# Moving twelve of 32 leaf additions of a block to two accumulating DMAs

## The chip, the cores and the metric

The kernel runs on one core of a Trainium2 chip. The metric is the time of the device for one execution, in microseconds (us). The kernel before has a median of 1343.75 us over three runs (1343.56 to 1353.91). The engines are TensorE (PE in the rows, PEld for its weight loads), VectorE (DVE), ScalarE (ACT), GpSimd (POOL) and the SP queue, which only issues transfers.

## The reference

1024 samples each look up 39 rows of 16 numbers in 39 tables. On these a compressed interaction network of three layers runs, and on its sums a small multilayer network:

```python
e = jnp.stack([tbl_0[ids[:, 0]], ...], axis=1)          # 1024 x 39 x 16
for idx, s in enumerate([128, 128, 128]):
    w = weights[idx].reshape(39, fk, s)
    out = jnp.einsum('bid,bjd,ijs->bsd', x0, xk, w) + biases[idx][None, :, None]
    outs.append(out); xk = out
z = jnp.sum(jnp.concatenate(outs[1:], axis=1), axis=-1)  # 1024 x 256
h = jnp.maximum(jnp.concatenate([z, dense_ctx], 1) @ W_top1 + b_top1, 0.0)
h = jnp.maximum(h @ W_top2 + b_top2, 0.0)
y = h @ W_top3
```

The part that matters here is the second layer: for each point (a sample and one of its 16 dimensions) the products of x1 with 39 weight blocks of 128 x 128, each scaled by x0 of its field and summed over the 39 fields, plus the bias.

## The kernel before, in words

The 16,384 points are worked through in blocks of 128 points. Four blocks (c = 0 to 3) form a quad of 512 points, 32 quads (q) in all. Quads run in pairs (par = 0 or 1), eight quads form a segment. Each engine has its own program, written out by hand in a fixed order; the order between engines is set by semaphores alone. A quad is 40 slots, ten field groups (n) for each of its four blocks.

**TensorE** (lines 288 to 433). In each slot `post` (lines 318 to 320) makes the products of up to four fields, 128 x 512, in three matmuls into one of five PSUM banks, bank n mod 5. The split of the values into a high part `vh` and a low part `vl` gives the three. Before it writes a bank it waits until the group that had the bank five slots ago is scaled: `act_scaled` for the groups 0, 1, 2, 3, 5, 6, 7 and 8, `dve_scaled` for the groups 4 and 9. Slot 0 of a quad also waits for `vh_ready` and `vl_ready`. Between the slots stand the first layer of the next quad (`layer0`, line 302, after slots 1, 6, 11, 16, 21, 26 and 31), the transposes of x (line 294, after slot 5), the product `gram` of the second layer's result y with x (line 328, after slots 3, 8, 13 and 18, for the quad before) and, in one quad of eight, the third layer (`layer2`, line 339).

**ScalarE** scales the eight ACT groups, field by field, out of PSUM into leaves of the tile `m` (line 464, 31 instructions a block). `m` has two halves of 32 leaves of 128 numbers a partition, used by blocks in turn. Group 0 of a block first waits until the block two before, which had the same half, is summed (`summed`). Between slots ScalarE also makes x (line 449, after slot 6), `vh` (line 454, after slot 32) and keeps the gram results (line 471, after slots 4, 9, 14 and 19).

**VectorE** scales groups 4 and 9 and adds them onto leaves that ScalarE has written: group 4 onto the leaves of group 2 (8 to 11), group 9 onto those of group 7 (24 to 27) (line 574, four instructions each). Leaf 31 holds the bias. Then it sums the 32 leaves in five steps (`add`, line 593): 16 onto 16, 8 onto 8, 4 onto 4, 2 onto 2, and the last into `y`. The steps of a block run while the next block is being worked on: steps 0 to 2 ahead of that block's group 4, steps 3 and 4 behind it. Between stand the products of field pairs for the first layer (`product`, line 557, seven a quad), `diagonal` (line 601, in c = 2) and `split_v`, which makes `vl` for the next quad (line 563, in c = 3).

**GpSimd** looks up the table rows with 11 indirect DMAs a quad (`lookups`, line 270), two quads ahead. It copies their indices first (line 282) and waits for the stores of the quad that had the buffer. It does nothing else.

**SP** stores the looked-up rows to DRAM in turned order (`store`, line 202), and loads from there x (line 212), `fields` (line 216) and the seven pair tiles (line 220), each as soon as the tile that it overwrites has been used.

After the last quad the five steps of the last block, the last grams, the third layer of the last segment and the multilayer network follow.

Of the kernel before, what the change touches and what calls it, by code (L numbers as in the profile page):

```python
# [7 lines left out]
ALU = mybir.AluOpType  # L8
# [12 lines left out]
QBLOCKS = 4  # L21
QPOINTS = QBLOCKS * P
QUADS = POINTS // QPOINTS
# [11 lines left out]
LOOKUPS = -(-QSAMPLES // PARTS)  # L35
# [6 lines left out]
ACT_GROUPS = (0, 1, 2, 3, 5, 6, 7, 8)  # L42
BANKS = 5
RING = BANKS - 1
NA, ND = len(ACT_GROUPS), len(DVE_GROUPS)
SLOTS = QBLOCKS * GROUPS

LEAVES = 32
STEPS = 5  # L50
ONTO = {4: 2, 9: 7}
STORED = 16 * PARTS
# [13 lines left out]
def bass_dlrm_cin_tower(nc, t):  # L66

    with ExitStack() as ctx:
# [6 lines left out]
        def sem(name):  # L75
            return ctx.enter_context(nc.semaphore(name))
# [3 lines left out]
        idx = sb("idx", [LROWS, QUADS * LOOKUPS], I32)  # L80
        idx_raw = sb("idx_raw", [LROWS, QUADS * LOOKUPS], I32)
        idx_now = sb("idx_now", [LROWS, 2, LOOKUPS], I32)
        base = sb("base", [LROWS, 1])
        looked = sb("looked", [LROWS, 2, LOOKUPS, D])
# [15 lines left out]
        m = sb("m", [P, 2, LEAVES, S])  # L100
        y = sb("y", [P, QBLOCKS, S])
# [34 lines left out]
        idx_staged = sem("idx_staged")  # L136
        lookups_begun = sem("lookups_begun")
# [4 lines left out]
        looked_up = [sem(f"looked_up{i}") for i in range(2)]  # L142
        xt_stored = sem("xt_stored")
# [10 lines left out]
        t_ready = sem("t_ready")  # L154
        act_scaled = sem("act_scaled")
        dve_scaled = sem("dve_scaled")
        summed = sem("summed")
        xd_ready = sem("xd_ready")
        g_made = sem("g_made")
# [102 lines left out]

        @block.gpsimd
        def _(pool):
            pool.wait_ge(idx_ready, 1)

            def lookups(par, rows):

                for n in range(LOOKUPS):
                    nc.gpsimd.indirect_dma_start(  # L270
                        out=looked[:, par, n, :], out_offset=None, in_=t["tables"],
                        in_offset=bass.IndirectOffsetOnAxis(ap=rows[:, n:n + 1], axis=0),
                    ).then_inc(looked_up[par], 16)

            for q in range(2):
                lookups(q, idx[:, q * LOOKUPS:(q + 1) * LOOKUPS])

            with pool.Fori(1, QUADS // 2) as j:
                for par in range(2):
                    q = 2 * j + par  # L280
                    pool.wait_ge(looked_up[par], j * (16 * LOOKUPS))
                    nc.gpsimd.tensor_copy(idx_now[:, par, :], idx[:, bass.ds(q * LOOKUPS, LOOKUPS)]).then_inc(idx_staged, 1)
                    pool.wait_ge(xt_stored, (q - 1) * STORED)
                    pool.wait_ge(idx_staged, q - 1)
                    pool.sem_inc(lookups_begun, 1)
                    lookups(par, idx_now[:, par, :])

        @block.tensor
        def _(pe):
# [65 lines left out]
            def quad(q, par, seg=None, n=2, last=False):  # L355

                for at in range(SLOTS):
                    if at == TURN_X_AT and not last:
# [179 lines left out]
        @block.vector  # L538
        def _(dve):
            nc.vector.memset(x[:, :, :, F:FX], 1.0).then_inc(x_one, 1)  # L540

            dve.wait_ge(idx_in, 32)
            nc.vector.tensor_copy(idx_f, idx_raw[:]).then_inc(prep, 1)
            dve.wait_ge(prep, 1)
            nc.vector.tensor_scalar(idx[:], idx_f, base[:, 0:1], None, ALU.add).then_inc(idx_ready, 1)

            dve.wait_ge(w0_in, 32)
            nc.vector.tensor_tensor(w0[:], w0[:], w0t[:], ALU.add).then_inc(w0_ready, 1)

            dve.wait_ge(w1h_ready, 1)  # L550
            nc.vector.tensor_tensor(w1l[:], w1raw, w1h[:].bitcast(F32), ALU.subtract).then_inc(w1l_ready, 1)

            def product(q, par, tile):

                dve.wait_ge(fields_in, (q + 1) * 16)
                dve.wait_ge(pairs_in[tile], (q + 1) * 16)
                nc.vector.tensor_tensor(pairs[0:ROWS, tile, :], pairs[0:ROWS, tile, :], fields[:, par, :],  # L557
                                        ALU.mult).then_inc(pairs_ready, 1)

            def split_v(q, par):  # L560

                dve.wait_ge(vh_ready, q + 1)
                nc.vector.scalar_tensor_tensor(vl[:, par, :], pv[:, :], b0[:, 0:1], vh[:, par, :].bitcast(F32),  # L563
                                               ALU.add, ALU.subtract).then_inc(vl_ready, 1)

            def scale(q, par, c, n):

                b = q * QBLOCKS + c
                dve.wait_ge(x_ready, q + 1)
                dve.wait_ge(act_scaled, b * NA + ACT_GROUPS.index(ONTO[n]) + 1 + RING)  # L570
                dve.wait_ge(t_ready, b * GROUPS + n + 1)
                for k, (i, onto) in enumerate(zip(FIELDS[n], FIELDS[ONTO[n]])):
                    mm = m[:, c % 2, leaf(onto), :]
                    ins = nc.vector.scalar_tensor_tensor(mm, pt[:, n % BANKS, k * S:(k + 1) * S], x[:, par, c, i:i + 1], mm,  # L574
                                                         ALU.mult, ALU.add)
                ins.then_inc(dve_scaled, 1)

            def add(q, c, step, first=False):

                b, half = q * QBLOCKS + c, LEAVES >> (step + 1)  # L580
                mm = m[:, c % 2, :, :]
                if step == 0:
                    dve.wait_ge(act_scaled, (b + 1) * NA + RING)
                    dve.wait_ge(dve_scaled, (b + 1) * ND + 1)
                else:
                    dve.wait_ge(summed, (b + 2) * STEPS + step)
                if step < STEPS - 1:
                    out, a, e = mm[:, 0:half, :], mm[:, 0:half, :], mm[:, half:2 * half, :]
                else:
                    if not first:  # L590
                        dve.wait_ge(g_made, (q - 1) * QBLOCKS + c + 1)
                    out, a, e = y[:, c, :], mm[:, 0, :], mm[:, 1, :]
                nc.vector.tensor_tensor(out, a, e, ALU.add).then_inc(summed, 1)  # L593

            def diagonal(q, par, first=False):

                dve.wait_ge(x_ready, q + 1)
                if not first:
                    dve.wait_ge(g_made, q * QBLOCKS)
                rows = QBLOCKS * FX  # L600
                nc.vector.tensor_tensor(  # L601
                    xd[:].rearrange("p c i b -> p (c i) b"),
                    x[:, par, :, :].rearrange("p c i -> p (c i)").unsqueeze(2).to_broadcast([P, rows, BLOCK_SAMPLES]),
                    mask[:].unsqueeze(1).to_broadcast([P, rows, BLOCK_SAMPLES]), ALU.mult).then_inc(xd_ready, 1)

            def quad(q, par, n=2, ahead=2):

                for c in range(QBLOCKS):
                    before = (q, c - 1) if c else (q - 1, QBLOCKS - 1)
                    sums = c > 0 or n > 0  # L610
                    if sums:
                        add(*before, 0)
                        add(*before, 1)
                        add(*before, 2)
                    scale(q, par, c, 4)
                    if sums:
                        add(*before, 3)
                        add(*before, 4, n == 0 or (n == 1 and c == 0))
                    if c < 2 and ahead > 0:
                        product(q + 1, 1 - par, 2 * c + 2)  # L620
                        product(q + 1, 1 - par, 2 * c + 3)
                    if c == 1 and ahead > 0:
                        product(q + 1, 1 - par, 6)
                    if c == 2:
                        diagonal(q, par, n == 0)
                    if c == 3 and ahead > 0:
                        split_v(q + 1, 1 - par)
                    if c == 3 and ahead > 1:
                        product(q + 2, par, 0)
                        product(q + 2, par, 1)  # L630
                    scale(q, par, c, 9)

            dve.wait_ge(consts_in, 16 * 6)
            for tile in range(TILES):
                product(0, 0, tile)
            split_v(0, 0)
            for tile in range(2):
                product(1, 1, tile)

            quad(0, 0, 0)  # L640
            quad(1, 1, 1)
            with dve.Fori(1, QUADS // 2 - 1) as j:
                quad(2 * j, 0)
                quad(2 * j + 1, 1)
            quad(QUADS - 2, 0, ahead=1)
            quad(QUADS - 1, 1, ahead=0)
            for step in range(STEPS):
                add(QUADS - 1, 3, step)
# [65 lines left out]
```

## Time and profile before

| What | Value |
|---|---|
| Median of three runs | 1343.75 us |
| The profiled execution | 1346.7 us |
| Its span on the core | 1344.5 us |
| TensorE busy in the span | 1282.5 us (95%) |
| ScalarE busy | 1157.1 us (86%) |
| VectorE busy | 1102.4 us (82%) |
| GpSimd busy | 469.3 us (35%) |
| Mean granted TensorE clock | 0.994 of full speed |

The profiled execution lies 2.95 us above the median; 2.2 us of it lie outside the span. In every view times are microseconds from the start of the span, unless marked ns. "Busy" for an engine is the time in which at least one of its instructions was under way. Instructions of one engine overlap in part, so that the sum of their durations is larger than the busy time; what an instruction takes from its engine in a row of them is the distance between their starts.

### The profile page before, as it was taken

To read this page: it belongs to the slowest core of one execution; us is meant where nothing else is said; L and a number is where in the kernel's file an instruction comes from. 1 tells how busy PE (TensorE), PEld (TensorE's weight loads), DVE (VectorE), ACT (ScalarE), POOL (GpSimd) and SP (SyncE) were. 2 spreads that over 40 slices of the span, in tenths; PEclk is the share of its full clock that TensorE was granted. 3 is DMA by queue.
4 is the path that set the end of the run, shared out by engine and by line. 5 is a ranking of instruction groups with operands and counts; after the bars stand their busy time and mean duration, and the time that the engine had idled before them with its cause. 6 is when DMAs were issued, how large, how long until landed. Compare 5 with 4: busy or idle time off the path is not lost.

```text
span 1344.5 us, 22673 instructions
## 1 busy us (share of the span) xinstructions
PE 1282.5 (95%) x5072; PEld 931.5 (69%) x5072; DVE 1102.4 (82%) x1957; ACT 1157.1 (86%) x4186; POOL 469.3 (35%) x386
## 2 busy tenths in 40 slices
PE   0799999999999999999999999999999999999998
PEld 0477777777777777777787777777777777777553
DVE  2499999999868999999958999999967999999800
ACT  1599999999869999999959999999968999999812
POOL 7775333344431334444412444443313440000000
PEclk9899999999999999999999999999999999999999
DMA  6532122222212222222212222222211222111000
GB/s 176 155 101 61 53 57 67 67 62 60 60 24 63 68 67 55 63 63 60 61 33 62 59 60 61 66 59 60 62 46 48 61 61 64 57 36 35 0 1 0
DMA packets 60217, 79.86 MB, mean 59 GB/s; under 512 B 12859, under 2 KB 25936, under 8 KB 60156
## 3 DMA queue, kind: packets, MB, share of 16 engines
q1 hardware_dynamic: 46504, 72.91, 17.9%
q0 software_dynamic: 11264, 2.70, 2.8%
q10 hardware_dynamic: 2388, 3.60, 0.9%
q8 instruction: 20, 0.33, 0.1%
q14 instruction: 41, 0.34, 0.1%
HBM read 74.00 MB, written 5.12 MB: 59 GB/s over the span
## 4 chain that ended last, share of the span: by engine, by line
PE 58%; DVE 28%; issue 6%; ACT 5%; POOL 1%; DVEq 1%; DMA 1%; SPq 0%; ACTq 0%
DVE m L593 15%; PE pt L318 12%; PE pt L320 11%; PE pt L319 11%; PE pv L302 9%; DVE m L574 8%; PE px L339 5%; PE pg L328 4%; ACT m L464 4%; DVE xd L601 3%; DVE vl L563 1%; PE px L294 1%; POOL looked L270 1%; PE pt L415 1%; PE pt L351 1%
## 5 line engine op out<-in xcount | busy, mean ns | idle before, releaser
L464 ACT ACTIVATE m<-pt,x 128x128 f32<-128x128 f32 x3968 | 1078.3, 429 | 90.5 <-PE pt L320 71.0
L270 POOL DMA_INDIRECT looked<-tables_dram,idx_now x330 | 432.3, 1310 | 626.8 <-DMA xt_dram<-looked 531.9
L318 PE MATMUL pt<-w1h,vh 128*128 128x512 f32 (+1 forms) x1280 | 631.1, 493 | 17.4 <-DVE vl L563 13.5
L593 DVE TENSOR_TENSOR m<-m 128x2048 f32<-128x2048 f32 (+3 forms) x512 | 592.4, 1157 | 14.7 <-DVE m L574 0.5
L320 PE MATMUL pt<-w1h,vl 128*128 128x512 f32 (+1 forms) x1280 | 499.3, 390 | 0.0
L319 PE MATMUL pt<-w1l,vh 128*128 128x512 f32 (+1 forms) x1280 | 498.5, 389 | 0.0
L574 DVE SCALAR_TENSOR_TENSOR m<-pt,x,m 128x128 f32<-128x128 f32 x1024 | 287.4, 343 | 114.4 <-PE pt L320 110.5
L318 PEld LDWEIGHTS pt<-w1h,vh 128*128 128x128 f32 x1280 | 240.9, 188 | 132.0 <-issue 54.9
L319 PEld LDWEIGHTS pt<-w1l,vh 128*128 128x128 f32 x1280 | 242.0, 189 | 96.7 <-issue 50.3
L320 PEld LDWEIGHTS pt<-w1h,vl 128*128 128x128 f32 x1280 | 240.9, 188 | 52.1
L302 PE MATMUL pv<-pairs,w 117*128 117x512 f32 x448 | 231.0, 599 | 10.8 <-DVE pairs L557 10.8
L557 DVE TENSOR_TENSOR pairs<-pairs,fields 117x512 f32<-117x512 f32 x224 | 143.0, 684 | 8.3 <-DMA pairs<-xt_dram 8.3
L302 PEld LDWEIGHTS pv<-pairs,w 117*128 117x128 f32 x448 | 85.7, 192 | 34.3 <-issue 8.9
L328 PE MATMUL pg<-xd,y 128*128 128x320 f32 x256 | 90.1, 433 | 1.9 <-ACT g L471 1.9
L339 PE MATMUL px<-g,w 128*128 128x256 f32 x312 | 77.5, 379 | 0.6 <-ACT g L471 0.6
L471 ACT ACTIVATE g<-pg 128x320 f32 (+1 forms) x128 | 67.5, 527 | 2.9 <-PE pg L328 2.9
L339 PEld LDWEIGHTS px<-g,w 128*128 128x128 f32 x312 | 58.6, 189 | 15.2 <-issue 6.4
L328 PEld LDWEIGHTS pg<-xd,y 128*128 128x128 f32 x256 | 47.0, 189 | 9.6 <-issue 4.0
L601 DVE TENSOR_TENSOR xd<-x,mask 128x1280 f32<-128x1280 f32 x32 | 47.5, 1485 | 0.0
L593 DVE TENSOR_TENSOR y<-m 128x128 f32<-128x128 f32 x128 | 37.4, 292 | 9.6
L294 PE MATMUL px<-ident,xrow 39*128 39x39 f32 x128 | 14.2, 237 | 25.8 <-DMA xrow<-xt_dram 25.8
L490 ACT ACTIVATE m<-pt,bt 128x512 f32<-128x512 f32 x11 | 7.6, 687 | 33.8 <-PE pt L353 24.5
(38 smaller groups left out, 187.6 us busy)
## 6 DMA issues: line engine op xcount, KB each, us to landing
pairs<-xt_dram SPq DMA_DIRECT2D x224, 234.0 KB
fields<-xt_dram SPq DMA_DIRECT2D x32, 234.0 KB
looked<-tables_dram,idx_now POOLq DMA_INDIRECT x330
xt_dram<-looked SPq DMA_DIRECT2D x64, 53.6 KB
xrow<-xt_dram SPq DMA_DIRECT2D x32, 78.0 KB
xt_dram<-looked SPq DMA_DIRECT2D x32, 48.8 KB
pairs<-wt_dram SPq DMA_DIRECT2D x2, 512.0 KB
w<-w_dram ACTq DMA_DIRECT2D x1, 409.5 KB
```

Source lines behind the costliest of these rows:

```text
L270: nc.gpsimd.indirect_dma_start(out=looked[:, par, n, :], out_offset=None, in_=t["tables"], in_offset=bass.IndirectOffsetOnAxis(ap=rows[:, ...
L302: pe.matmul(pv[:, :], w0[:, tile, :], pairs[0:ROWS, tile, :], start=(tile == 0), stop=(tile == TILES - 1)).then_inc(pairs_used, 1)
L318: pe.matmul(out, vh[:, par, pts], w1h[:, cols], start=True, stop=False)
L319: pe.matmul(out, vh[:, par, pts], w1l[:, cols], start=False, stop=False)
L320: pe.matmul(out, vl[:, par, pts], w1h[:, cols], start=False, stop=True).then_inc(t_ready, 1)
L328: pe.matmul(pg[:, 0:FX * BLOCK_SAMPLES], y[:, c, :], xd[:, c, :, :].rearrange("p i b -> p (i b)"), start=True, stop=True).then_inc(g_made, 1)
L339: mm = pe.matmul(pz, w2[:, i, :], g[:, i, :], start=(i == 0), stop=(i == F - 1))
L464: ins = nc.scalar.activation(m[:, c % 2, leaf(i), :], pt[:, n % BANKS, k * S:(k + 1) * S], ACT.Copy, scale=x[:, par, c, i:i + 1])
L557: nc.vector.tensor_tensor(pairs[0:ROWS, tile, :], pairs[0:ROWS, tile, :], fields[:, par, :], ALU.mult).then_inc(pairs_ready, 1)
L574: ins = nc.vector.scalar_tensor_tensor(mm, pt[:, n % BANKS, k * S:(k + 1) * S], x[:, par, c, i:i + 1], mm, ALU.mult, ALU.add)
L593: nc.vector.tensor_tensor(out, a, e, ALU.add).then_inc(summed, 1)
L601: nc.vector.tensor_tensor(xd[:].rearrange("p c i b -> p (c i) b"), x[:, par, :, :].rearrange("p c i -> p (c i)").unsqueeze(2).to_broadcast ...
```

## The change

Once group 3 is scaled by ScalarE and group 4 by VectorE, the leaves 8 to 15 of a block are final. GpSimd then issues a DMA that adds them onto leaves 0 to 7 (4 KB a partition, 512 KB in all). Once group 6 is scaled, a second adds leaves 20 to 23 onto 16 to 19 (2 KB a partition, 256 KB). VectorE sums the other twenty: 24 to 31 onto 0 to 7, 4 to 7 onto 0 to 3, 16 to 19 onto 0 to 3, 2 and 3 onto 0 and 1, and the last into y. Still five steps, of 8, 4, 4, 2 and 1 leaves instead of 16, 8, 4, 2 and 1. Step 0 waits for the first DMA, step 2 for the second.

All five steps now stand behind the next block's group 4. The products of c = 0 and 1, the diagonal and the first of the two products of c = 3 now stand ahead of group 4, and `split_v` stands between group 4 and the steps.

GpSimd's program is now tied to the blocks: for each block two lookups, the first DMA, a lookup, the second DMA, until the eleven lookups are out. The lookups run three quads ahead in that program, so that those for quad 2 stand ahead of quad 0.

```diff
+            def add_low(q, c):
+                b = q * QBLOCKS + c
+                pool.wait_ge(act_scaled, b * NA + ACT_GROUPS.index(3) + 1 + RING)
+                pool.wait_ge(dve_scaled, b * ND + 1 + 1)
+                pool.sem_inc(additions_begun, 1)
+                pool.dma_start(m[:, c % 2, 0:8, :], m[:, c % 2, 8:16, :], accum_op=ALU.add).then_inc(low_added[c], 16)
+
+            def add_mid(q, c):
+                b = q * QBLOCKS + c
+                pool.wait_ge(act_scaled, b * NA + ACT_GROUPS.index(6) + 1 + RING)
+                pool.sem_inc(additions_begun, 1)
+                pool.dma_start(m[:, c % 2, 16:20, :], m[:, c % 2, 20:24, :], accum_op=ALU.add).then_inc(mid_added[c], 16)
+
+            def quad(q, par, before, looks=True):
+                n = 0
+                if looks:
+                    stage(q + 3, 1 - par, before)
+                for c in range(QBLOCKS):
+                    for add, count in ((add_low, 2), (add_mid, 1)):
+                        if looks:
+                            for _ in range(min(count, LOOKUPS - n)):
+                                lookup(1 - par, idx_now[:, 1 - par, :], n)
+                                n += 1
+                        add(q, c)
...
             def add(q, c, step, first=False):
...
                 if step == 0:
+                    dve.wait_ge(low_added[c], (q + 1) * 16)
                     dve.wait_ge(act_scaled, (b + 1) * NA + RING)
                     dve.wait_ge(dve_scaled, (b + 1) * ND + 1)
                 else:
                     dve.wait_ge(summed, (b + 2) * STEPS + step)
-                if step < STEPS - 1:
-                    out, a, e = mm[:, 0:half, :], mm[:, 0:half, :], mm[:, half:2 * half, :]
-                else:
+                n, other = ((8, 24), (4, 4), (4, 16), (2, 2), (1, 1))[step]
+                if step == 2:
+                    dve.wait_ge(mid_added[c], (q + 1) * 16)
+                out = mm[:, 0:n, :]
...
+                nc.vector.tensor_tensor(out, mm[:, 0:n, :], mm[:, other:other + n, :], ALU.add).then_inc(summed, 1)
...
                 for c in range(QBLOCKS):
                     before = (q, c - 1) if c else (q - 1, QBLOCKS - 1)
-                    sums = c > 0 or n > 0
-                    if sums:
-                        add(*before, 0)
-                        add(*before, 1)
-                        add(*before, 2)
-                    scale(q, par, c, 4)
-                    if sums:
-                        add(*before, 3)
-                        add(*before, 4, n == 0 or (n == 1 and c == 0))
                     if c < 2 and ahead > 0:
                         product(q + 1, 1 - par, 2 * c + 2)
                         product(q + 1, 1 - par, 2 * c + 3)
...
+                    if c == 3 and ahead > 1:
+                        product(q + 2, par, 0)
+                    scale(q, par, c, 4)
                     if c == 3 and ahead > 0:
                         split_v(q + 1, 1 - par)
+                    if c > 0 or n > 0:
+                        for step in range(STEPS):
+                            add(*before, step, n == 0 or (n == 1 and c == 0))
                     if c == 3 and ahead > 1:
-                        product(q + 2, par, 0)
                         product(q + 2, par, 1)
                     scale(q, par, c, 9)
```

## Rows read from the trace of the kernel before

**Rows 1.** Page: DMA queues; packets, MB, share of 16 engines' span.
```profile
q1 hardware_dynamic: 46504, 72.91, 17.9%
q0 software_dynamic: 11264, 2.70, 2.8%
```

**Rows 2.** Busy us of PE, PEld, DVE, ACT, POOL in one quad; clock, DMA share, GB/s.
```profile
615.80:652.60 36.80, 36.34 (x147) 26.80 (x147) 34.23 (x62) 35.46 (x132) 15.15 (x13) 1.00 0.23 61
```

**Rows 3.** Waits over the whole span: total us, times, longest us.
```profile
PE pt L318 <- DVE vl L563: 13.5, 25, 1.8
PE pt L318 <- DVE m L574: 2.3, 3, 1.1
ACT m L464 <- PE pt L320: 71.0, 138, 7.8
```

**Rows 4.** Waits from 615.8 to 652.6, one ordinary quad.
```profile
ACT m L464 <- PE pt L320: 0.7, 3, 0.2
PE pt L318 <- DVE vl L563: 1.0, 2, 0.5
```

**Rows 5.** Chain that ended last, pieces in order: start, us, what.
```profile
617.02 0.24 PE pt L319
617.49 0.86 PE pv L302 x2
619.74 0.54 PE pg L328 x2
```

**Rows 6.** VectorE by form over the span: busy us, mean ns, idle before.
```profile
L593 DVE TENSOR_TENSOR m<-m 128x2048 f32<-128x2048 f32 x128 | 293.7, 2295 | 5.9 <-DVE m L574 0.5
L593 DVE TENSOR_TENSOR m<-m 128x1024 f32<-128x1024 f32 x128 | 156.8, 1225 | 4.4
L593 DVE TENSOR_TENSOR m<-m 128x512 f32<-128x512 f32 x128 | 88.7, 693 | 4.4
L593 DVE TENSOR_TENSOR m<-m 128x256 f32<-128x256 f32 x128 | 53.1, 415 | 0.0
L593 DVE TENSOR_TENSOR y<-m 128x128 f32<-128x128 f32 x128 | 37.4, 292 | 9.6
L557 DVE TENSOR_TENSOR pairs<-pairs,fields 117x512 f32<-117x512 f32 x224 | 143.0, 684 | 8.3 <-DMA pairs<-xt_dram 8.3
```

**Rows 7.** Timeline, second half of a quad: start, us, engine, line, releaser.
```profile
636.63 11.96 ACT L464 ACTIVATE m<-pt,x 128x128 f32<-128x128 f32 x43 [0.22 <-PE pt L320]
...
648.41 0.40 PE L320 MATMUL pt<-w1h,vl 128*128 128x512 f32 x1
...
649.03 5.05 ACT L464 ACTIVATE m<-pt,x 128x128 f32<-128x128 f32 x19
...
649.89 1.12 DVE L574 SCALAR_TENSOR_TENSOR m<-pt,x,m 128x128 f32<-128x128 f32 x4
...
651.59 0.74 DVE L563 SCALAR_TENSOR_TENSOR vl<-pv,b,vh 128x512 fp32r<-128x512 f32 x1
651.74 0.40 PE L320 MATMUL pt<-w1h,vl 128*128 128x512 f32 x1
...
652.58 0.49 PE L318 MATMUL pt<-w1h,vh 128*128 128x512 f32 x1 [0.44 <-DVE vl L563]
```

**Rows 8.** Timeline, a lookup of GpSimd beside VectorE's steps.
```profile
618.08 2.95 POOL L270 DMA_INDIRECT looked<-tables_dram,idx_now  x1 [0.30 <-issue]
...
617.86 4.28 DVE L593 TENSOR_TENSOR m<-m 128x2048 f32<-128x2048 f32 x3
```

**Rows 9.** Line 270 over the span: duration ns min/median/max.
```profile
L270 POOL DMA_INDIRECT looked<-tables_dram,idx_now x330: 995/999/3064, 39.8 to 1106.0; - x165
```

**Rows 10.** Chain near the start: a lookup's landing, from its issue's start.
```profile
37.76 2.35 DMA looked<-tables_dram,idx
```

**Rows 11.** Timeline, after the last quad.
```profile
1271.48 2.05 PE L351 MATMUL pt<-z,pairs 128*128 128x512 f32 x2 [1.07 <-issue]
1271.92 4.74 DVE L593 TENSOR_TENSOR m<-m 128x2048 f32<-128x2048 f32 x4
```

More of the change, by code:

```diff
@@ L156, in bass_dlrm_cin_tower @@
         dve_scaled = sem("dve_scaled")
+        additions_begun = sem("additions_begun")
+        low_added = [sem(f"low_added{c}") for c in range(QBLOCKS)]
+        mid_added = [sem(f"mid_added{c}") for c in range(QBLOCKS)]
         summed = sem("summed")
@@ L264, in _, with lookup, stage @@
         def _(pool):
+            def lookup(par, rows, n):
+                nc.gpsimd.indirect_dma_start(
+                    out=looked[:, par, n, :], out_offset=None, in_=t["tables"],
+                    in_offset=bass.IndirectOffsetOnAxis(ap=rows[:, n:n + 1], axis=0),
+                ).then_inc(looked_up[par], 16)
+            def stage(q, par, before):
+                pool.wait_ge(looked_up[par], before * (16 * LOOKUPS))
+                nc.gpsimd.tensor_copy(idx_now[:, par, :], idx[:, bass.ds(q * LOOKUPS, LOOKUPS)]).then_inc(idx_staged, 1)
+                pool.wait_ge(xt_stored, (q - 1) * STORED)
+                pool.wait_ge(idx_staged, q - 1)
+                pool.sem_inc(lookups_begun, 1)
@@ L265, in _ @@
             pool.wait_ge(idx_ready, 1)
-            def lookups(par, rows):
+            for par in range(2):
                 for n in range(LOOKUPS):
[L270 to L286, printed above, removed]
+                    lookup(par, idx[:, par * LOOKUPS:(par + 1) * LOOKUPS], n)
@@ L288, in _ @@
+            stage(2, 0, 1)
+            for n in range(LOOKUPS):
+                lookup(0, idx_now[:, 0, :], n)
+            quad(0, 0, 1)
+            with pool.Fori(0, (QUADS - 4) // 2) as j:
+                quad(2 * j + 1, 1, j + 2)
+                quad(2 * j + 2, 0, j + 2)
+            quad(QUADS - 3, 1, 0, looks=False)
+            quad(QUADS - 2, 0, 0, looks=False)
+            quad(QUADS - 1, 1, 0, looks=False)
         @block.tensor
@@ L578, in add @@
             def add(q, c, step, first=False):
-                b, half = q * QBLOCKS + c, LEAVES >> (step + 1)
+                b = q * QBLOCKS + c
                 mm = m[:, c % 2, :, :]
                 if step == 0:
+                    dve.wait_ge(low_added[c], (q + 1) * 16)
                     dve.wait_ge(act_scaled, (b + 1) * NA + RING)
@@ L586, in add @@
                     dve.wait_ge(summed, (b + 2) * STEPS + step)
-                if step < STEPS - 1:
-                    out, a, e = mm[:, 0:half, :], mm[:, 0:half, :], mm[:, half:2 * half, :]
-                else:
+                n, other = ((8, 24), (4, 4), (4, 16), (2, 2), (1, 1))[step]
+                if step == 2:
+                    dve.wait_ge(mid_added[c], (q + 1) * 16)
+                out = mm[:, 0:n, :]
+                if step == STEPS - 1:
                     if not first:
                         dve.wait_ge(g_made, (q - 1) * QBLOCKS + c + 1)
-                    out, a, e = y[:, c, :], mm[:, 0, :], mm[:, 1, :]
-                nc.vector.tensor_tensor(out, a, e, ALU.add).then_inc(summed, 1)
+                    out = y[:, c, :].unsqueeze(1)
+                nc.vector.tensor_tensor(out, mm[:, 0:n, :], mm[:, other:other + n, :], ALU.add).then_inc(summed, 1)
             def diagonal(q, par, first=False):
```

## The prediction

> **What bounds the kernel now.** The page first: TensorE is busy for 95% of the span, ScalarE for 86%, VectorE for 82%. The stretch of one ordinary quad is sharper: of 36.8 us TensorE is busy for 36.34, ScalarE for 35.46, VectorE for 34.23 [rows 2]. All three are nearly full, so the question is who still makes TensorE wait. Over the whole span it waits 13.5 us in 25 pieces for `vl` (0.54 us each) and 2.3 us for VectorE's scaled group [rows 3]; no other wait of it between the first and the last quad reaches 2 us. In the quad looked at, the window holds the `vl` wait at both its edges, 1.0 us for two [rows 4].
>
> TensorE's own work in a quad, from starts to starts: 36 full slots of three matmuls at 0.235 (0.70), 4 slots of three fields at about 0.53, seven first-layer pairs at 0.86, four grams at 0.54, the transposes at about 0.4 [rows 5]. That is 25.4 + 2.1 + 6.0 + 2.2 + 0.4 = 36.1 us, and 36.3 with the slower first matmul after each switch, as its busy time says [rows 2]. Nothing that VectorE is spared can take an ordinary quad below that. The most to be had is the 13.5 + 2.3 = 15.8 us of [rows 3].
>
> Where the `vl` wait comes from is to be seen in the second half of a quad [rows 7]. Slot 34 ends at 648.41 + 0.24 = 648.65, so VectorE could scale group 4 of c = 3 from about 648.9 (ScalarE starts 0.22 after a slot, same rows). It starts at 649.89, because the steps 0 to 2 stand ahead of it. Behind it follow steps 3 and 4 and only then `split_v`, 651.59 to 652.33. TensorE has nothing left after 651.74 + 0.40 and starts the next quad at 652.58, 0.44 idle.
>
> **The change part by part.**
>
> *The steps.* Before: 2.295 + 1.225 + 0.693 + 0.415 + 0.292 = 4.92 us a block. After, with 8, 4, 4, 2 and 1 leaves: 1.225 + 0.693 + 0.693 + 0.415 + 0.292 = 3.32 us [rows 6]. Over 128 blocks VectorE is spared 205 us. Almost none of it is on the path: only what made TensorE wait counts.
>
> *The new order.* `split_v` stands ahead of the steps: group 4 from 648.9 to 650.0, `split_v` to 650.8 (0.74, rows 7), while TensorE is through with its quad at about 652.1. The wait for `vl` goes, 13.5 us. What is late next I follow in the same quad. The steps of c = 2 end at 650.8 + 3.4 = 654.2; then a product, 0.68 [rows 6], to 654.9, then group 9, 1.12, to 656.0. TensorE needs that bank in slot 4 of the next quad: 652.1 + 4 slots of 0.70 + 0.86 + 0.54 = 656.3. That fits by about 0.3 us. ScalarE's group 0 of the next quad needs the same steps: it is free at 649.03 + 5.05 = 654.1, so it may wait 0.1, and TensorE needs its bank only at slot 5, 657.0, when it has been done for 1.7 us. One block earlier, the steps of c = 1 run from about 641.5 to 644.9; ScalarE reaches slot 30 at 636.63 + 31 x 0.278 = 645.2. That also fits, by 0.3, and behind it stands TensorE's slot 38, which has 0.65 more (650.75 against slot 33 scaled at 650.1). So moving all steps behind group 4 uses up most of what their shortening gives. It costs nothing while both DMAs are in time.
>
> ScalarE has little room: it waits only 0.7 us for TensorE in this quad [rows 4]. If TensorE runs 0.45 ahead, 0.25 is left. I therefore don't count the full 13.5 but take 0.1 off each of 25 boundaries, and nothing for the other 2.3: a gain of 11 us.
>
> *The two DMAs, on GpSimd.* A quad has 11 lookups with a distance of 1.3 us (1.00 and 0.30 between), 14.3 us. Eight DMAs are added. The trace shows no direct DMA of GpSimd. Nearest is a lookup: 995 ns at the least, 999 in the median, 3064 at the most, for 117 descriptors [rows 9]; here 128. I take 1.0 and keep 3.1. Eight of them are 8 to 25 us, with the lookups 24 to 39 against 36.3: it fits except at the very end of the bound. Behind `add_mid` of c = 2 wait the last lookups, and behind these SP's store of that quad; the turned x is needed some ten slots later, so SP's queue loses no time that anyone sees.
>
> The long lookups have a cause that this change touches: the one at 618.08 took 2.95 us, and it began 0.2 us after a 2.3 us step of VectorE [rows 8]. Every first DMA is released by group 4, just as VectorE begins its steps. A rule of the Trainium skill bears on that (SBUF — State Buffer, Who interferes with whom): a VectorE instruction with two SBUF inputs holds off a GpSimd instruction that reads SBUF until it ends, not one that only writes. 
>
> *The two DMAs, under way.* Landing after the descriptors: 2.35 - 1.0 = 1.35 us [rows 10]. Transfer: the hardware queue moved 72.91 MB in 17.9% of 1344.5 us, which is 303 GB/s over 16 engines; the software queue, with rows of 64 B, 2.70 MB in 2.8%, which is 72 GB/s [rows 1]. For 0.524 MB that is 1.7 and 7.3 us, for 0.262 MB 0.9 and 3.6. An addition also has to read its target; my estimate is twice the first rate's time, 3.5 and 1.7 us, and 4.5 for the larger beside SP's transfers, which hold the engines for 23% [rows 2]. Rows of 4 KB are nearer to SP's 2 KB rows than to 64 B, so I take this. The Trainium skill (Collectives: The Full Stack, The bandwidth ceiling) says the same: a reducing transfer runs at half the rate because of its second read, not because of the addition. No row here shows it.
>
> First DMA from release to landing: 1.0 + 1.35 + 4.5 = 6.9 us; from both sides 1.0 + 1.35 + 1.7 = 4.1 and 3.1 + 1.35 + 7.3 = 11.8. Time to spare: from group 4 of one block to that of the next TensorE has ten slots, 6.9 us, and what stands between: 10.0 us (c = 0 to 1), 9.1 (1 to 2), 8.6 (2 to 3, and 0.75 of `split_v`), 8.3 (3 to 0). In the tightest place, c = 2 to 3, VectorE has 0.3 us more. So the DMA may take 9.7 us before TensorE waits. 6.9 leaves 2.8. The second DMA is half as large, released by group 6 and needed 1.9 us after the first; it has more room.
>
> *The end.* The last steps run from 1271.92 beside the multilayer network's first matmuls, which started at 1271.48 [rows 11], and the first gram is over ten us away. Nothing is won or lost there.
>
> *Sum.* 1346.7 - 11 = 1335.7 for the profiled execution, which lies 2.95 above the median: 1333.
>
> **The rivals.**
>
> *A wait for the first DMA takes the place of the `vl` wait (slower).* For it: GpSimd blocked as in rows 8 in each block (3.1), and a rate of the addition nearer to the 64 B rows'. Against it: the size of the rows. It decides from 9.7 us from release to landing. At 11.0, TensorE waits 1.3 us in each of 31 quads, 40 us: 1343.75 - 13.5 + 40 = 1370. At the far end, 11.8, it is 1395. With the 72 GB/s the two transfers of a block alone need 10.9 us and would set the pace themselves, over 1500; I give that 3 in 100 within this rival.
>
> *No change.* The DMAs land near 10 us, or ScalarE, with its 0.25 us of room, takes the 0.45 us over, since it now waits at group 0 of c = 3 and c = 0 for sums that end when it arrives. For it: the margins of 0.1 to 0.3. Against it: TensorE has four banks ahead of ScalarE, and its next need is 0.65 to 1.7 us off. The time is 1342.
>
> *All waits for VectorE go,* the 2.3 us too, and ScalarE gives nothing back: 1343.75 - 15.8 = 1328.
>
> **How the numbers follow.** The measurement of this kernel tells about 1% (13.4 us) from no change. The forecast, a gain of 8 to 13 us and 1333, has 0.36; all waits gone, over 1% faster, 0.18; no change 0.20; slower by the DMA 0.26. So faster 0.18 and a little of the forecast's edge, 0.20; same 0.54; slower 0.26. The likeliest case alone spans 1330 to 1337. The range runs from 1328 to 1378: it leaves out the upper part of the slow rival and little below.
>
> **What would show it.** Right: no wait of TensorE for `split_v`'s line, VectorE's busy time down to about 900 us, ordinary quads of 36.3 to 36.5 us; a busy share of the DMA engines near 80% in a quad (23% and 5.2 of 9.1 us; near 50% if the second read is free); the second half of a quad without idle time of VectorE ahead of step 0. Wrong: VectorE idle ahead of its 128x1024 step, released by a DMA; GpSimd's new instructions at 2 to 3 us; ScalarE waiting for sums at group 0; a quad above 36.8 us.

## The result, and the profile after

The changed kernel has a median of 1325.3 us over four runs (1323.73 to 1327.41), beside 1344.88 us of the kernel before (1343.56 to 1353.91, one run more than stands behind the 1343.75 of the prediction). The ratio is 0.9852 with a 95% interval of 0.9831 to 0.9873. It is faster by 1.5%. That is more than the forecast of 1333 and lies 2.7 us below the range, which began at 1328, the time that the prediction gave for "all waits for VectorE go".

The profiled execution took 1327.41 us, its span is 1325.6 us, 18.9 less than before. From the page after: engines' busy time, the DMA queues, and the chain that ended last (the work that, followed back from the last instruction, set the time).

```profile
PE 1279.3 (97%) x5072; PEld 935.2 (71%) x5072; DVE 908.4 (69%) x1957; ACT 1146.4 (86%) x4186; POOL 658.8 (50%) x642
...
q0 software_dynamic: 48128, 103.38, 45.3%
q1 hardware_dynamic: 46504, 72.91, 17.3%
...
PE 91%; ACT 3%; DVE 2%; DMA 1%; POOL 1%; issue 1%; SPq 0%; DVEq 0%; ACTq 0%
```

VectorE is spared 194 us. The chain is now TensorE for 91%. On the page before VectorE held 28% of it, which is its share of the chain and not what sparing it would win:

```profile
PE 58%; DVE 28%; issue 6%; ACT 5%; POOL 1%; DVEq 1%; DMA 1%; SPq 0%; ACTq 0%
```

TensorE's waits after, over the whole span, answer to [rows 3]:

```profile
PE pt L358 <- DVE vl L603: 1.8, 1, 1.8
...
PE pt L358 <- DVE m L614: 0.6, 1, 0.6
```

The wait of 1.8 us for `vl` stands at the start of the kernel, in both traces. So of the 13.5 us in 25 waits before, 11.7 us in 24 waits belonged to the quads, 0.49 each, and these are gone. The waits between 60 and 1210 us of the trace before:

```profile
PE pt L318 <- DVE vl L563: 11.7, 24, 0.5
```

One ordinary quad (one without the third layer) from transposes to transposes, after, in the columns of [rows 2]:

```profile
735.68:771.73 36.05, 36.05 (x147) 26.87 (x148) 28.03 (x62) 35.10 (x132) 21.74 (x22) 1.00 0.71 150
```

And before, in the same cut:

```profile
621.68:658.44 36.76, 36.32 (x148) 26.78 (x148) 34.19 (x62) 35.10 (x131) 15.11 (x13) 1.00 0.23 61
```

This quad went from 36.76 to 36.05 us: 0.71 us, not the 0.44 that the idle time showed [rows 7]. Every second ordinary quad took 36.84 or 36.85 us before. From the starts of the transposes in both traces the 26 ordinary quads behind the first two are 19.1 us shorter in all, 0.73 each. TensorE is now busy for all of its quad, and for 0.27 us less than before although its work is the same. The quads with the third layer did not change (53.0 us). The start of the kernel is 1.4 us shorter, and what follows the last transposes is 1.5 us longer. The mean granted clock of TensorE in its last 74 us was 0.91 of full speed, beside 0.94 in the last 72.5 us before; whether that is all of the 1.5 us was not looked into. The end of a quad after, in the timeline, answers to [rows 7]:

```profile
762.84 1.13 DVE L614 SCALAR_TENSOR_TENSOR m<-pt,x,m 128x128 f32<-128x128 f32 x4 [2.29 <-PE pt L360]
763.88 0.74 DVE L603 SCALAR_TENSOR_TENSOR vl<-pv,b,vh 128x512 fp32r<-128x512 f32 x1
764.54 3.13 DVE L636 TENSOR_TENSOR m<-m 128x1024 f32<-128x1024 f32 x4
767.79 0.29 DVE L636 TENSOR_TENSOR y<-m 128x128 f32<-128x128 f32 x1
768.00 0.69 DVE L597 TENSOR_TENSOR pairs<-pairs,fields 117x512 f32<-117x512 f32 x1
768.60 1.12 DVE L614 SCALAR_TENSOR_TENSOR m<-pt,x,m 128x128 f32<-128x128 f32 x4
...
768.20 4.23 ACT L504 ACTIVATE m<-pt,x 128x128 f32<-128x128 f32 x16 [0.15 <-DVE y L636]
...
769.92 0.64 PE L358 MATMUL pt<-w1h,vh 128*128 128x512 f32 x1
```

This is the walk of the prediction almost to the tenth: `vl` is ready at 764.62, 1.8 us after group 4 began (1.9 foreseen), ScalarE waits 0.15 us for the sums (0.1 foreseen), group 9 ends at 769.72 and TensorE writes its bank in slot 4 at 769.92 (0.3 of room foreseen, 0.2 there). The first DMA on GpSimd, with duration in ns (min/median/max) and us from the start of its issue to its landing:

```profile
L291 POOL DMA_DIRECT2D m<-m x128: 845/982/1012, 56.5 to 1248.0; - x128
...
DMA to landing us min/median/max: 4.4/5.2/8.7
```

VectorE waited for the DMAs 3.2 us in all, twice in 128 blocks.

### The profile page after: what moved, and what is told of

The parts are those of the page before. It is cut to its first block, busy times and chain, and to the rows that moved or that the text cites. A ratio compares the mean times of both kernels' runs of the same rounds, so it can differ in the third digit from the quotient of the medians.

```text
span 1325.6 us, 23656 instructions
## 1 busy us (share of the span) xinstructions
PE 1279.3 (97%) x5072; PEld 935.2 (71%) x5072; DVE 908.4 (69%) x1957; ACT 1146.4 (86%) x4186; POOL 658.8 (50%) x642
## 4 chain that ended last, share of the span: by engine, by line
PE 91%; ACT 3%; DVE 2%; DMA 1%; POOL 1%; issue 1%; SPq 0%; DVEq 0%; ACTq 0%
PE pt L358 21%; PE pt L360 21%; PE pt L359 21%; PE pv L342 14%; PE px L379 5%; PE pg L368 5%; ACT m L504 2%; DVE m L636 1%; PE px L334 1%; PE pt L455 1%; PE pt L391 1%; PE pt L393 1%; POOL looked L272 1%; DMA m<-m 1%; PE pt L392 1%
## 5 line engine op out<-in xcount | busy, mean ns | idle before, releaser
L272 POOL DMA_INDIRECT looked<-tables_dram,idx_now x330 | 381.7, 1157 | 124.8 <-issue 108.4
L636 DVE TENSOR_TENSOR m<-m 128x512 f32<-128x512 f32 (+2 forms) x512 | 389.8, 761 | 16.3 <-DMA m<-m 3.2
L291 POOL DMA_DIRECT2D m<-m x128 | 124.2, 970 | 408.0 <-DVE m L614 311.2
L298 POOL DMA_DIRECT2D m<-m x128 | 119.6, 934 | 48.3 <-ACT m L504 47.3
L511 ACT ACTIVATE g<-pg 128x320 f32 (+1 forms) x128 | 71.1, 556 | 4.1 <-PE pg L368 4.0
```

Of the source, the lines that this page charges most:

```text
L272: nc.gpsimd.indirect_dma_start(out=looked[:, par, n, :], out_offset=None, in_=t["tables"], in_offset=bass.IndirectOffsetOnAxis(ap=rows[:, ...
L291: pool.dma_start(m[:, c % 2, 0:8, :], m[:, c % 2, 8:16, :], accum_op=ALU.add).then_inc(low_added[c], 16)
L636: nc.vector.tensor_tensor(out, mm[:, 0:n, :], mm[:, other:other + n, :], ALU.add).then_inc(summed, 1)
```

## The experiments

The experiments were run in three groups of four kernels, each group on one chip beside runs of the kernel before: 1346.79 us (first group: experiments 1, 2, 5 and the first kernel of 4), 1344.35 (second: the repeat of 1, and 3), 1344.5 (third: the second kernel of 4, and 6 and 7).

**1. Only `split_v` moved.** One part of the new order, in the kernel before; no DMA adds anything.

```diff
                     scale(q, par, c, 4)
+                    if c == 3 and ahead > 0:
+                        split_v(q + 1, 1 - par)
                     if sums:
                         add(*before, 3)
...
-                    if c == 3 and ahead > 0:
-                        split_v(q + 1, 1 - par)
```

> The kernel before, with one edit: split_v in c = 3 stands right behind group 4, ahead of steps 3 and 4 of the sums. No DMA adds anything, VectorE still makes 4.92 us of steps a block. Theory A (the gain of the change is the wait of TensorE for vl at each quad's end, 0.70 us from matmul start to matmul start, and nothing else): split_v then ends at about 651.7 in the quad that starts at 615.8, before TensorE's 652.0, and the later VectorE work still fits by 0.3 us or more; the time is 1325 to 1328, as with the whole change. Rival B (VectorE's work has to shrink, because it is busy for 34.2 of 36.8 us and is late elsewhere once the quad is shorter): 1335 to 1345. In the trace: A wants ordinary quads of 36.05 us and no wait of TensorE for VectorE; B a new wait for group 4 or 9.

Measured: 1327.66 us, ratio 0.9842 (0.9784 to 0.99). Ordinary quads take 36.09 us, TensorE has no wait for `vl` but the first. To see whether the DMAs give anything beyond it, both kernels ran again side by side.

> The changed kernel once more, beside the next three on the same chip, to compare it with the one-line reordering. Theory A (TensorE's own work is all that is left in an ordinary quad): 1324 to 1327, and the reordering within 2 us of it. Rival B (the DMAs still give something that the reordering alone does not): this one 3 us or more ahead.

> The kernel before with only split_v moved ahead of the steps 3 and 4 of the sums, as before in e1_split_first. Theory A: 1324 to 1328. Rival B: 1328 to 1332, 3 us or more behind the changed kernel.

Measured: 1326.91 us (ratio 0.9853, 0.9828 to 0.9877) with the DMAs, 1327.37 us (0.9863, 0.9846 to 0.9879) without. They can't be told apart by their times: 0.5 us lies between them, and each interval reaches 2 to 3 us to either side. By the traces an ordinary quad takes 36.05 us with the DMAs and 36.09 without, about 1 us over 26 quads. Theory A holds, rival B falls: all of the gain but about 1 us is one instruction of 0.74 us that no longer stands behind two short sums. The end of a quad without DMAs:

```profile
640.07 1.12 DVE L574 SCALAR_TENSOR_TENSOR m<-pt,x,m 128x128 f32<-128x128 f32 x4
641.10 0.74 DVE L563 SCALAR_TENSOR_TENSOR vl<-pv,b,vh 128x512 fp32r<-128x512 f32 x1
...
642.15 0.49 PE L318 MATMUL pt<-w1h,vh 128*128 128x512 f32 x1
```

**2. The new order without the DMAs.** VectorE's order of the changed kernel, put into the kernel before with its steps over 32 leaves.

```diff
                     scale(q, par, c, 4)
                     if c == 3 and ahead > 0:
                         split_v(q + 1, 1 - par)
                     if c > 0 or n > 0:
                         for step in range(STEPS):       # 16, 8, 4, 2, 1 leaves, no DMA
                             add(*before, step, ...)
```

> The kernel before with the new order of VectorE (products and diagonal ahead of group 4, then split_v, then all five steps), but all 32 leaves summed by VectorE as before, and no accumulating DMAs. Theory A: the steps, 5.0 us in a row, end at 655.8 instead of 654.2 by the prediction's walk, group 9 at 657.6 where TensorE needs it at 656.3, and ScalarE's group 0 of c = 3 waits 1.3 us for sums; TensorE loses 1.4 to 3 us a quad, so 1365 to 1415. So the DMAs pay for the new order. Rival B (the order alone is what gains, and VectorE's length does not matter): 1325 to 1335.

Measured: 1415.72 us, ratio 1.0492 (1.0429 to 1.0554), just above the upper end of what A gave. TensorE waits for group 4 or 9, ScalarE for sums (total us, times, longest):

```profile
ACT m L464 <- DVE y L593: 84.0, 86, 1.6
...
PE pt L318 <- DVE m L574: 38.7, 45, 1.3
```

So the change holds two things of opposite sign. With the full steps the new order is 69 us slower than the kernel before, although `split_v` is early; with the steps shortened by the DMAs it is as fast as the one early `split_v` alone. In this kernel the DMAs pay for the new order and for at most about 1 us more. Whether they would have gained as much in the old order, where shorter steps also let `split_v` begin earlier, was not run and stays open.

**3. How a late `vl` becomes time.** Experiment 1 with a useless addition on VectorE ahead of `split_v`, of 128 or 512 numbers a partition.

```diff
                     if c == 3 and ahead > 0:
+                        nc.vector.tensor_tensor(pad[:, 2, 0:128], pad[:, 0, 0:128], pad[:, 1, 0:128], ALU.add)
                         split_v(q + 1, 1 - par)
```

> The reordering alone, with one useless VectorE addition of 128 x 128 (0.29 us) ahead of split_v. It measures how a late vl is turned into time. In the trace of e1_split_first vl was ready at 641.84 and TensorE's next start 642.15; a start follows vl by 0.25. Theory A (what counts is the distance from start to start, 0.235 without a wait; the idle time in the rows begins only at the modelled end of the matmul ahead, 0.40 after its start, and leaves out 0.17 us): vl at 642.13, start at 642.38, 0.23 us lost in each of about 25 quads, 1331 to 1333 (5 to 6 us above the reordering alone), with idle rows of only 0.06. Rival E (the idle rows are the loss): 1.5 us above it.

> The same with a useless addition of 128 x 512 (0.69 us) ahead of split_v. Theory A: start at 642.78, 0.63 us lost in each of about 25 quads, 15 to 16 us above the reordering alone, 1341 to 1344, with idle rows of 0.46 each, 11.5 in all. Rival E (the idle rows are the loss): 11.5 us above it, 1337 to 1339. Ordinary quads, from transposes to transposes, are 36.7 us by A and 36.5 by E.

Measured: 1333.47 us and 1341.72 us, 6.1 and 14.4 us above the reordering on the same chip. Ordinary quads take 36.29 and 36.69 us, against 36.09, which over 26 quads is 5.2 and 15.6 us. With the short filler no wait for `vl` is in the rows at all except the first (1.8 us). A small one, of 0.06 us, had been expected. The loss shows in the starts alone:

```profile
644.43 0.40 PE L321 MATMUL pt<-w1h,vl 128*128 128x512 f32 x1
644.80 0.50 PE L319 MATMUL pt<-w1h,vh 128*128 128x512 f32 x1
645.14 0.40 PE L320 MATMUL pt<-w1l,vh 128*128 128x512 f32 x1
```

From 644.43 to 644.80 are 0.37 us where 0.235 would do, and the next start follows after 0.34. With the long filler:

```profile
577.40 0.40 PE L321 MATMUL pt<-w1h,vl 128*128 128x512 f32 x1
578.18 0.49 PE L319 MATMUL pt<-w1h,vh 128*128 128x512 f32 x1 [0.38 <-DVE vl L566]
578.51 0.40 PE L320 MATMUL pt<-w1l,vh 128*128 128x512 f32 x1
```

```profile
PE pt L319 <- DVE vl L566: 11.1, 25, 1.8
```

That line is over the whole span and holds the 1.8 us at the start of the kernel, so 9.3 us in 24 waits belong to the quads. Idle time is counted from 577.40 + 0.40 = 577.80, but without a wait the next matmul would have begun 0.235 after the last, at 577.63: the row counts from the modelled end of the matmul ahead. The row shows 0.38 us; the quad is 0.60 us longer. Rival E is refuted by the short filler (1.5 us expected, 6.1 measured). For the long one A's 15 to 16 us is slightly high by the times (14.4) and right by the quads (36.69, foreseen 36.7).

**4. When is the first DMA late?** Released only by VectorE's group 9, and then by ScalarE's group 6.

```diff
                 pool.wait_ge(act_scaled, b * NA + ACT_GROUPS.index(3) + 1 + RING)
-                pool.wait_ge(dve_scaled, b * ND + 1 + 1)
+                pool.wait_ge(dve_scaled, b * ND + 2 + 1)
...
-                    for add, count in ((add_low, 2), (add_mid, 1)):
+                    for add, count in ((add_mid, 2), (add_low, 1)):
```

> The changed kernel, with the first (512 KB) DMA released only when VectorE has scaled group 9, four to five slots later, and issued behind the second DMA. Theory A (TensorE waits once the first DMA lands more than 9.7 us after group 4; it now lands 5.8 after it): released about 4.1 us later, landing 1 us later still behind the other transfer, so about 11 us and 1 to 2 us of stall in the tight quads' second halves: 1350 to 1390, with VectorE idle ahead of its 128x1024 step and released by the DMA. Rival C (room is larger than worked out, since a stall shifts the rest): 1325 to 1332.

Measured: 1466.28 us, ratio 1.0865 (1.0799 to 1.0932), far above what was expected. The rows show why:

```profile
641.74 1.13 DVE L614 SCALAR_TENSOR_TENSOR m<-pt,x,m 128x128 f32<-128x128 f32 x4 [0.62 <-PE pt L360]
645.46 3.14 DVE L636 TENSOR_TENSOR m<-m 128x1024 f32<-128x1024 f32 x4 [2.59 <-DMA m<-m]
648.74 0.29 DVE L636 TENSOR_TENSOR y<-m 128x128 f32<-128x128 f32 x1
648.95 1.13 DVE L614 SCALAR_TENSOR_TENSOR m<-pt,x,m 128x128 f32<-128x128 f32 x4
```

```profile
640.52 0.87 POOL L291 DMA_DIRECT2D m<-m  x1 [3.45 <-DVE m L614]
...
650.69 0.91 POOL L291 DMA_DIRECT2D m<-m  x1 [2.34 <-DVE m L614]
```

Group 9 stands behind the steps on VectorE. So the DMA is issued at 640.52, lands, lets the steps run from 645.46 to 649.03, then group 9 to 650.08, and only that releases the next, at 650.69: a loop of 10.2 us a block, where TensorE needs 9.0. My expectation had treated the delay as a shift, not as a loop. This edit also puts the first DMA behind the second one in GpSimd's program, and the two were not tried apart. The second kernel delays the release outside that loop:

```diff
-                pool.wait_ge(act_scaled, b * NA + ACT_GROUPS.index(3) + 1 + RING)
+                pool.wait_ge(act_scaled, b * NA + ACT_GROUPS.index(6) + 1 + RING)
```

> The changed kernel with the first DMA released by ScalarE's group 6 instead of group 3, some 2 to 3 us later, order as it is. Theory A (the first DMA lands 5.8 us after group 4 and may take 9.7; the release by group 9 was slow because VectorE's group 9 stands behind the very steps that wait for the DMA, a loop of release, DMA, steps and group 9 of about 10 us a block): 1324 to 1329, no idle time of VectorE ahead of step 0 in ordinary quads. Rival G (any later release costs its full delay): over 1370.

Measured: 1327.64 us, ratio 0.9864 (0.9844 to 0.9883), quads of 36.05 us. In the quads looked at, the issue begins 3.8 us after the start of group 4 for c = 0 and 4.1 us for c = 3 (701.41 to 705.22, 729.24 to 733.35), 2.1 us later than in the changed kernel (735.40 to 737.13, 762.84 to 764.87). It costs nothing, and rival G falls. In the tighter place the DMA lands, with the median of 5.0 us, at about 733.35 + 5.0 = 738.35, and the steps begin at 738.89. So some 8.0 of the 9.7 us of room were used; that the rest is there was not shown, nor that a delay as long as in the first kernel would be cheap outside the loop.

**5. Additions against copies.** Both DMAs as plain copies of the same size. The leaves 0 to 7 and 16 to 19 are overwritten, so part of the second layer's sum is left out.

```diff
-                pool.dma_start(m[:, c % 2, 0:8, :], m[:, c % 2, 8:16, :], accum_op=ALU.add).then_inc(low_added[c], 16)
+                pool.dma_start(m[:, c % 2, 0:8, :], m[:, c % 2, 8:16, :]).then_inc(low_added[c], 16)
```

> The changed kernel with both DMAs as plain copies of the same size instead of additions, so the sums of the second layer are not those of the reference: leaves 0 to 7 and 16 to 19 are overwritten. It measures what the addition itself costs the DMA engines. Theory A (an addition reads its target too, so it holds the engines for up to twice as long): time unchanged, 1324 to 1328, share of the DMA engines in an ordinary quad down from 71% to about 50%, first landing from 5.2 to about 4 us. Rival D (the additions move at the copying rate): share and landing as they are.

Measured: 1323.16 us over two runs, ratio 0.9816 (0.9742 to 0.989), which can't be told from the changed kernel's 0.9852, and quads of 36.05 us again. The queue and the first DMA:

```profile
q0 software_dynamic: 39936, 103.38, 21.9%
```

```profile
L291 POOL DMA_DIRECT2D m<-m x128: 533/587/600, 57.9 to 1249.5; - x128
...
DMA to landing us min/median/max: 2.8/2.9/5.3
```

In an ordinary stretch the DMA share is 44% instead of 71%. Without the lookups' 2.0% (the same queue in experiment 1) that is 19.9% against 43.3%: the packets of the additions held the DMA engines 2.2 times as long as those of the copies (2.1 times in both kernels of experiment 4, by the same sum from 38.8% of 1468.7 us and 43.3% of 1326.8 us). The first addition lands 2.3 us later and takes GpSimd 0.98 instead of 0.59 us. D falls, and A's sizes were too high: it gave a share of about 50% and a landing after about 4 us. The Trainium skill (Collectives: The Full Stack, The bandwidth ceiling) puts the reducing transfers of a ring between cores at half the rate of copies, for their second read. The factor here agrees, a little below half the rate; that the second read is the reason was not shown.

**6. Without the second DMA.** VectorE adds leaves 20 to 23 itself, in a sixth step of 0.69 us.

```diff
-                n, other = ((8, 24), (4, 4), (4, 16), (2, 2), (1, 1))[step]
+                n, other = ((8, 24), (4, 4), (4, 20), (4, 16), (2, 2), (1, 1))[step]
```

> The changed kernel without the second DMA: VectorE adds leaves 20 to 23 onto 0 to 3 itself, a sixth step of 0.69 us. Theory A (in the new order VectorE's chain at the quad's end fits with only about 0.2 us: in the changed kernel group 9 of c = 3 ends at 769.72 and TensorE writes that bank at 769.92): the chain is 0.7 longer, TensorE loses about 0.5 us a quad, 12 to 15 us in all, 1337 to 1342, waiting for VectorE's scaled group in slot 4. Rival F (the margins are wider than they look, the second DMA buys nothing): 1324 to 1329.

Measured: 1344.85 us, ratio 1.0001 (0.9988 to 1.0015): the whole gain is gone. The wait is where it was expected, slot 4 of the next quad:

```profile
655.87 0.70 PE L367 MATMUL pg<-xd,y 128*128 128x320 f32 x2
656.78 0.50 PE L357 MATMUL pt<-w1h,vh 128*128 128x512 f32 x1 [0.21 <-DVE m L613]
```

The size was again a little too small (18 us against 12 to 15), for the reason of experiment 3: 0.21 us of idle time stand in the row, but the second matmul of the slot starts at 657.12, 1.25 us after the gram; without a wait, at a later gram in the same trace, the distance is 0.77 (662.41 - 661.64). So 0.48 us are lost there, and an ordinary quad takes 36.5 to 36.8 us, 0.6 more than 36.05 in the mean; where the other 0.1 goes was not looked up. F falls: the new order has 0.2 us to spare, and the second DMA is needed to keep it there; without either the loss is that of experiment 2.

**7. A lighter TensorE.** Groups 0 and 5 leave out the product of the low part, 8 matmuls a quad, in the changed kernel and in experiment 1.

```diff
+                if n in (0, 5):
+                    pe.matmul(out, vh[:, par, pts], w1l[:, cols], start=False, stop=True).then_inc(t_ready, 1)
+                else:
```

> The changed kernel with less work for TensorE: groups 0 and 5 of each block leave out the product of the low part, 8 matmuls of 0.235 us a quad, 1.9 us (the result is a little less exact for it). It asks what comes next below TensorE. Theory A: ScalarE, busy 35.1 of 36.05 us in an ordinary quad, becomes the bound at 35.4 to 35.8 us; the quads with the third layer give the full 1.9; 1300 to 1318. In ordinary quads ScalarE has no wait for TensorE over 0.2 us in the second half.

> The reordering alone with the same matmuls left out. Theory A (the DMAs bought VectorE 205 us of slack that is worth nothing while TensorE is the bound): with a lighter TensorE the reordering alone gains less, VectorE being busy for 34.2 us a quad in a fixed order: 1310 to 1325, some us behind the changed kernel. Rival H (VectorE's slack is worth nothing even then, since ScalarE bounds both): within 2 us of the changed kernel with the same edit.

Measured: 1279.9 us (ratio 0.9532, 0.9498 to 0.9566) with the DMAs, 1292.03 us (0.96, 0.9579 to 0.962) without. Two things follow. ScalarE is not the bound at 35.4: in the trace with the DMAs ordinary quads take 34.4 to 34.5 us, 0.3 above the 36.05 - 1.88 = 34.17 of TensorE; ScalarE holds 16% of the chain there. And here the changed kernel, DMAs and new order together, is 12 us ahead: with `split_v` moved alone quads take 35.0 to 35.1 us, and TensorE waits for VectorE's scaled groups.

```profile
PE pt L318 <- DVE m L577: 16.4, 32, 1.1
```

Rival H falls, and so do A's sizes: even the lower ends of its ranges, 1300 and 1310, lay 20 and 18 us too high.

## Why the prediction was wrong

In short: the mechanism was right and the size was wrong. The term that failed is the 13.5 us for the wait for `vl`, which was read from idle time. The starts show 19.1 us over the ordinary quads. The reserve of 2.5 us for ScalarE, which was taken off it, was not there either.

**What bounds the kernel, and which wait goes: right.** TensorE waits for `vl` because `split_v` stands behind the steps; the new order takes that wait away. Experiment 1 shows that this alone gives the gain, to about 1 us.

**The floor of a quad: wrong.** The sum of starts gave 36.1 us, and 36.05 is what was measured. The prediction then raised it to 36.3 "as its busy time says". That busy time contained the stall: the last matmul ahead of a wait shows its full 0.40 us where in a row only 0.235 count, and the first behind it 0.33 to the next start. TensorE's busy time fell from 36.32 to 36.05 with the same work.

**The size of the gain: the step that failed.** I took 13.5 us of idle time for 25 waits, 0.54 each, and let all of it go. One of the 25 is the 1.8 us at the start, which stayed; the other 24 hold 0.49 us of idle time each. What a stall costs is more than that. From start to start in [rows 7] it is 652.58 - 651.74 = 0.84 us where 0.235 would do, 0.60 lost, and 0.10 more to the next start: 0.70, which is the 0.71 of the quad. Measured over the 26 ordinary quads it is 19.1 us, 0.73 each. Of the 2.3 us of other waits 1.7 stood near the end of the last quad and went, while the end of the kernel as a whole became longer; the other 0.6 are there after as well. Experiment 3 shows the rule by itself: quads 0.20 us longer, and 6.1 us between the medians, without a row of idle time. The rows that give the 0.70 stood beside the prediction.

**0.1 us off each boundary for ScalarE: wrong.** It waits 0.15 us for the sums and gives nothing back; experiment 7 shows that ScalarE can follow quads of 34.5 us. Its busy time of 35.1 us in 36.05 is no floor for it either.

**The sum,** 11 us, should have been some 18 to 19: 0.70 for each of 26 quads by [rows 7], 0.73 with the other quads of the same trace, which gives 1346.7 - 19.1 - 2.95 = 1325. That at most 15.8 us were to be had rested on the same idle times, and so did the lower end of the range. The rival "all waits for VectorE go", with a chance of 0.18, came nearest, and its 1328 is too high for the same reason.

**The new order fits by 0.1 to 0.3 us: right.** Steps that are longer by 1.6 us a block make it 5% slower than before (experiment 2), by 0.7 they cost the whole gain (experiment 6).

**The DMAs: right.** Foreseen were 1.0 us on GpSimd (0.98), 6.9 us from release to landing (5.8: 0.6 until the issue and 5.2) and a share of the engines near 80% in a quad (71%). The slower rival did not come: no issue was held off by VectorE's steps. It took 1012 ns at the most, while a lookup still took up to 2402. The Trainium skill (SBUF — State Buffer, Who interferes with whom) states that a VectorE instruction with two SBUF inputs gets in the way of a GpSimd instruction that reads SBUF, not of one that only writes it. The traces agree: 0.98 us for the DMA issued at 737.13, beside VectorE's steps from 736.44, against the 2.95 us of the lookup in [rows 8].

**The rival "no change" through ScalarE's wait for the sums: wrong.** The wait is there, 0.15 us, and costs nothing, since TensorE's lead over ScalarE covers it, as the prediction said against this rival.

## What to carry to other kernels

Size a stall of a pipelined engine by the distance between starts with and without it, never by the idle time in the rows; and take the floor from starts, not from busy time that includes stalls. When a change both shortens work and reorders it, ask first whether one move of the late instruction does it alone: here an instruction of 0.74 us moved ahead of two short ones gave the gain to about 1 us, with the DMA engines at 21% in a quad instead of 71%. Work taken off an engine that does not bound the kernel is slack, and here the slack was worth something only once the engine that bounds got lighter (12 us in experiment 7). A release should not hang on an instruction that stands behind its own waiter.

## What the runs showed of the hardware

- TensorE can lose 0.20 us a quad (5.2 us over 26 quads, 6.1 between the medians) with no idle time in the profile; a wait row of 0.38 us stood for 0.60. Its busy time holds part of a stall: 36.32 us with one, 36.05 without, for the same work.
- An accumulating DMA of 512 KB within SBUF took GpSimd 0.98 us and landed 5.2 us after its issue began (4.5 in the first kernel of experiment 4, where it ran apart from the other). The plain copy took 0.59 and 2.9. The additions held the DMA engines 2.1 to 2.2 times as long.
- With the DMA engines at 71% in a quad instead of 23%, the loads of pairs, fields and x delayed no engine between the first and the last quad.
